# Opening stages of a two-layer graph network: edge rows copied in memory, node stage reordered

## What was changed

In `start`, x is loaded in pieces of 112 and of 13 partitions. `src` and the edge type are no longer loaded whole into SBUF: the edge rows of the 768 whole tiles are copied from the inputs to `edges` by transfers from memory to memory, and each row gets 16 more words, the first `dst` of the next tile among them. `nodes0` has no gathers of neighbour rows. Normalizing is done two blocks ahead of the copies rather than for all blocks first; the four counting tables are made two and two; the store of block numbers goes through a transpose on TensorE and stands ahead of the third key store; the last items are worked out inside `edges0`.

```diff
 KW = 4
+PITCH = KW * P + 16
...
             for c in range(0, NB, CHUNK):
-                act.dma_start(net.x[0:NODES, c:c + CHUNK, :],
-                              x[c * NODES:(c + CHUNK) * NODES, :].rearrange("(b p) d -> p b d", p=NODES))\
-                    .then_inc(x_loaded, 16)
+                for p in (slice(0, EVEN), slice(EVEN, NODES)):
+                    act.dma_start(net.x[p, c:c + CHUNK, :],
+                                  x[c * NODES:(c + CHUNK) * NODES, :].rearrange("(b p) d -> p b d", p=NODES)[p, :, :])\
+                        .then_inc(x_loaded, 16)
...
-                sp.dma_start(raw[:, 0:full, k, :],
-                             v[0:body].rearrange("(j p e) -> p j e", p=P, e=P)).then_inc(loaded, 16)
+                if k == 0:
+                    sp.dma_start(raw[:, 0:full, k, :],
+                                 v[0:body].rearrange("(j p e) -> p j e", p=P, e=P)).then_inc(loaded, 16)
...
-            sp.wait_ge(loaded, 16 * 14)
-            sp.dma_start(net.edges.rearrange("(j p) c -> p j c", p=P),
-                         raw[:, :, :, :].rearrange("p j k e -> p j (k e)")).then_inc(kept, 16)
-            sp.wait_ge(kept, 16)
+            whole = full * P
+            for k, name in enumerate(("src", "edge_type_5", "dst")):
+                at = (k + 1) % 3
+                sp.dma_start(net.edges[0:whole, at * P:(at + 1) * P],
+                             a[name][0:body].rearrange("(t e) -> t e", e=P)).then_inc(kept, 16)
+            v = a["dst"]
+            for first, last in ((1, 1 + 47 * 16), (1 + 47 * 16, whole)):
+                sp.dma_start(net.edges[first:last, 3 * P:4 * P],
+                             v[first * P - 1:last * P - 1].rearrange("(t e) -> t e", e=P)).then_inc(kept, 16)
+            with nc.allow_non_contiguous_dma(reason="the first words of the next tile"):
+                for first, last in ((0, whole), (whole, whole + rows - 1)):
+                    sp.dma_start(net.edges[first:last, KW * P:PITCH],
+                                 v[(first + 1) * P:(last + 1) * P].rearrange("(t e) -> t e", e=P)[:, 0:PITCH - KW * P])\
+                        .then_inc(kept, 16)
...
+                sp.wait_ge(loaded, 16 * 12)
...
+            sp.wait_ge(kept, 16 * 11)
...
-        pool.wait_ge(self.next_ready, 1)
-        for j in range(L1.cols):
-            pool.indirect_dma_start(net.next1[:, j, :], None, net.edges.rearrange("t (k e) -> (t k) e", k=KW),
-                                    bass.IndirectOffsetOnAxis(ap=self.next_i[:, j:j + 1], axis=0))\
-                .then_inc(self.next_gathered, 16)
...
-            for k in range(2):
-                sp.dma_start(self.block_rows[k].rearrange("(j p) -> p j", p=P), self.which_i[:, k, :])\
-                    .then_inc(self.stored, 16)
+        sp.dma_start(self.block_rows.rearrange("(k e) -> k e", e=P), self.which_i[:, :]).then_inc(self.rows_kept, 16)
+        sp.wait_ge(self.rows_kept, 16)
...
+    def turn_which(self, pe):
+        pe.wait_ge(self.which_ready, 1)
+        pe.transpose(self.net.psum[0:2 * L1.cols, 3 * BANK + 3 * P:4 * BANK],
+                     self.which[:, :, :].rearrange("p a j -> p (a j)"), self.net.ident[:, :])\
+            .then_inc(self.blocks_turned, 1)
...
             it.load(sp)
-            it.turn_blocks(sp)
             for c in range(NB // SPLIT):
+                if c == 2:
+                    it.turn_blocks(sp)
...
             split(0)
+            it.take_blocks(dve)
+            it.mark(dve, 2, it.found_ends)
+            it.mark(dve, 3, it.found_ends)
             split(1)
+            it.bounds(dve)
             split(2)
             it.derive(dve)
             split(3)
             it.take(dve)
             split(4)
-            it.last_items(dve)
...
-            normalize(act, net, net.h, net.x, ACT.Relu, scale_ready, 1, normed)
+            act.wait_ge(scale_ready, 2)
...
+            normal(0)
+            normal(1)
...
             def evacuate(b):
+                if b + 2 < NB:
+                    normal(b + 2)
...
             for b in range(SPLIT):
                 project(b)
-            it.heaps(pe)
+            it.heaps(pe, 0)
             for b in range(SPLIT, NB + 1):
                 project(b)
+                if b == 2 * SPLIT + 2:
+                    it.turn_which(pe)
+                if b == 3 * SPLIT:
+                    it.heaps(pe, 1)
...
-            pieces = it.derive(dve)
+            pieces = chain(it.last_items(dve), it.derive(dve))
```

More of the change, by code:

```diff
@@ L12 @@
 from contextlib import ExitStack
+from itertools import chain
 import numpy as np
@@ L81 @@
 CHUNK = NB // 5
+EVEN = 112
 BUFS = 4
@@ L173, in build @@
         net.psum = ctx.enter_context(nc.psum_tensor("psum", [P, 8 * BANK], F32))
-        net.edges = nc.dram_tensor("edges", [TPAD, KW * P], I32).ap()
+        net.edges = nc.dram_tensor("edges", [TPAD, PITCH], I32).ap()
         net.local_rows = nc.dram_tensor("local_rows", [L0.cols * P * P], F16).ap()
@@ L229, in build @@
                 net.blocks0 = held0("blocks0", [1, L0.cols * P], I32)
-                net.own1 = held0("own1", [P, L1.cols, KW, P], I32)
-                net.next1 = held0("next1", [P, L1.cols, P], I32)
+                net.own1 = held0("own1", [P, L1.cols, PITCH], I32)
                 net.base1 = held0("base1", [P, L1.cols], F32)
+                net.bounds = held0("bounds", [P, 2, NB], F32)
                 q0 = held0("q0", [P, NB * 3 * D], BF16)
@@ L335, in _ @@
                              v[E - rest:E].rearrange("(p e) -> p e", p=1)).then_inc(loaded, 16)
-            sp.wait_ge(loaded, 16 * 14)
-            sp.dma_start(net.edges.rearrange("(j p) c -> p j c", p=P),
-                         raw[:, :, :, :].rearrange("p j k e -> p j (k e)")).then_inc(kept, 16)
-            sp.wait_ge(kept, 16)
+            whole = full * P
[12 more added lines that the diff above has]
+                        .then_inc(kept, 16)
+                at = whole + rows
+                sp.dma_start(net.edges[at - 1:at, KW * P:PITCH],
+                             v[at * P:at * P + PITCH - KW * P].rearrange("(t e) -> t e", t=1)).then_inc(kept, 16)
+                sp.wait_ge(loaded, 16 * 12)
+                sp.dma_start(net.edges[whole:TPAD, 0:KW * P],
+                             raw[:, full, :, :].rearrange("p k e -> p (k e)")).then_inc(kept, 16)
+                sp.dma_start(net.edges[0:1, 3 * P:4 * P], raw[0:1, 0, 3, :]).then_inc(kept, 16)
+                sp.dma_start(net.edges[at:TPAD, KW * P:PITCH], raw[rows:P, full, 0, P - PITCH + KW * P:P])\
+                    .then_inc(kept, 16)
+            sp.wait_ge(kept, 16 * 11)
         @block.vector
         def _(dve):
-            dve.wait_ge(loaded, 16 * 14)
+            dve.wait_ge(loaded, 16 * 12)
             dve.wait_ge(padded, 4)
@@ L350, in _ @@
             dve.tensor_scalar(net.flag[:, :], ps[0:1, 0:1], 0.0, None, ALU.is_gt)
-            dve.wait_ge(x_loaded, 16 * 6)
+            dve.wait_ge(x_loaded, 16 * 11)
             for b in range(NB):
@@ L417, in sweep @@
                     done = t + T if moving else t
-                    edge = net.edges[cols(t, 1), :]
+                    edge = net.edges[cols(t, 1), 0:KW * P]
                     settle(pool, passed_pool)
@@ L449, in _ @@
                     sweep(t, True)
-                pool.dma_start(net.edges[0:T, :],
-                               sorted_[0:T * words, :].rearrange("(t w) a -> t (w a)", w=words)).then_inc(final, 16)
-                pool.wait_ge(final, 16)
+                by_tile = sorted_[0:T * words, :].rearrange("(t w) a -> t (w a)", w=words)
+                pool.dma_start(net.edges[0:T, 0:words], by_tile).then_inc(final, 16)
+                pool.dma_start(net.edges[0:T - 1, words:PITCH], by_tile[1:T, 0:PITCH - words]).then_inc(final, 16)
+                pool.wait_ge(final, 32)
         @block.vector
@@ L590, in __init__ @@
         self.net, self.nc, self.ctx = net, nc, ctx
[L591 to L597, removed]
+        (self.loaded, self.v_done, self.found, self.summed, self.heaped, self.prefixed, self.located,
+         self.blocks_ready, self.gathered, self.own_gathered, self.floats_done, self.rows_ready,
+         self.stored, self.got_blocks, self.made, self.turned, self.copied, self.found_ends,
+         self.which_ready, self.blocks_turned, self.rows_kept) = sems(
+            nc, "i0", "loaded", "vector_done", "found", "summed", "heaped", "prefixed", "located",
+            "blocks_ready", "gathered", "own_gathered", "floats", "rows_ready", "stored",
+            "got_blocks", "made", "turned", "copied", "found_ends", "which_ready",
+            "blocks_turned", "rows_kept")
         self.edge_dst = self.sb("edge_dst", [P, 2, JT], I32)
@@ L609, in __init__ @@
         self.tile_i = self.sb("tile_i", [P, 2, NB], I32)
-        self.next_f = self.sb("next_f", [P, L1.cols], F32)
-        self.next_i = self.sb("next_i", [P, L1.cols], I32)
         self.which = self.sb("which", [P, 2, L1.cols], F32)
```

(184 more changed lines are left out.)

## The computation

```python
h = relu(layernorm(x))
Q, K, V = h @ Wq, h @ Wk, h @ Wv                       # layer 0, 8 heads of 16
score = exp(clip((K[src] * Q[dst]).sum(-1) / 4, -5, 5))
h_attn = segment_sum(V[src] * score, dst) / (segment_sum(score, dst) + 1e-6)
x = x + layer0_rest(h, h_attn)                         # Wo, two layer norms, W1, W2
h = relu(layernorm(x))
for r in range(5):                                     # layer 1, one softmax per edge type
    logits = (h[dst] @ W_Q[r] * (h[src] @ W_K[r])).sum(-1) / 4 + attn_bias[r]
    attn = segment_softmax(logits, dst, where=edge_types == r)
    out = out + segment_sum(attn * (h[src] @ W_V[r]), dst)
return x + layernorm(out @ out_proj_w.T + out_proj_b + h) * ln_gamma + ln_beta
```

## The kernel as it stood

| what | value |
|---|---|
| median of three runs | 2627.43 us |
| profiled execution | 2633.79 us, span 2631.9 us |
| `start` | 0 to 40.3 us |
| `nodes0` | 40.3 to 118 us |
| busy share of the span: PE, DVE, ACT, POOL | 79%, 64%, 46%, 66% |
| DMA queue of the direct transfers (q1) | 190,218 packets, 140.94 MB |
| store of the edge rows, issue to landing | 10.5 us, 1792 KB |
| gathers of edge rows in `nodes0` (GpSimd) | 7 + 8 own rows, 8 neighbours, 1.25 us apart in the timeline |

### Profiler output for the unedited kernel

How to read it: one execution, slowest core, us unless ns; L and a number is a source line. 1 busy time by engine, 2 the same in 40 slices (tenths; PEclk the granted TensorE clock), 3 DMA queues, 4 the chain that set the end, 5 groups by cost and what they waited for, 6 DMA issues and landing times. The chain is left out here.

```text
span 2631.9 us, 54805 instructions
## 1 busy us (share of the span) xinstructions
PE 2066.1 (79%) x11784; PEld 1689.5 (64%) x11785; DVE 1673.5 (64%) x3742; ACT 1202.4 (46%) x3809; POOL 1726.8 (66%) x1795
## 2 busy tenths in 40 slices
PE   2389989999999999976484777777778877778774
PEld 1188888988899999975243555555555555555543
DVE  3476765444444444446685777777777777777764
ACT  2244444444444444425663445444444454444453
POOL 1477777777777777740007777777777777777771
PEclk9655555555555555558696667767777677777776
DMA  3544444444444444462399766666666666666651
GB/s 86 147 126 124 123 122 120 130 129 130 129 130 129 129 129 129 130 117 21 115 332 302 198 160 157 157 159 159 159 155 160 160 157 160 157 160 158 156 122 36
DMA packets 278674, 378.97 MB, mean 144 GB/s; under 512 B 70988, under 2 KB 216169, under 8 KB 278619
## 3 DMA queue, kind: packets, MB, share of 16 engines
q0 software_dynamic: 84816, 235.59, 34.4%
q1 hardware_dynamic: 190218, 140.94, 20.0%
q10 hardware_dynamic: 3588, 1.84, 0.3%
HBM read 320.87 MB, written 57.33 MB: 144 GB/s over the span
## 5 line engine op out<-in xcount | busy, mean ns | idle before, releaser
L1879 POOL DMA_INDIRECT kv_<-kv,idx_ x912 | 878.5, 963 | 478.3 <-issue 264.7
L1193 POOL DMA_INDIRECT kv<-kv,idx x808 | 794.1, 983 | 278.8 <-issue 238.4
L1313 PE MATMUL psum<-msg,oh 128*128 128x128 f32 x1616 | 616.8, 485 | 43.0 <-issue 42.0
L2274 PE MATMUL psum<-q,oht_ 128*128 x2736 | 363.9, 257 | 214.1 <-DVE prod_ L2107 188.2
L2274 PEld LDWEIGHTS psum<-q,oht_ 128*128 128x128 bf16 x2736 | 263.2, 104 | 339.9 <-issue 275.9
L1313 PEld LDWEIGHTS psum<-msg,oh 128*128 128x128 f32 x1616 | 430.0, 325 | 66.6 <-issue 66.4
L1260 DVE TENSOR_TENSOR prod<-kv,psum 128x512 f32<-128x512 f32 x202 | 138.9, 688 | 469.7 <-DMA kv<-kv,idx 461.4
L1315 PEld LDWEIGHTS psum<-msg,oh 128*128 128x128 f32 x1616 | 435.0, 328 | 0.0
L2306 PE MATMUL psum<-msg_,oh_ 128*48 128x144 f32 x1824 | 349.7, 357 | 18.2 <-ACT oh_ L2058 14.5
L1315 PE MATMUL psum<-msg,oh 128*128 128x8 f32 x1616 | 346.8, 288 | 0.0
L1303 PE MATMUL psum<-q,oht 128*128 x2424 | 310.6, 298 | 35.8 <-DVE prod L1260 34.1
(11 more groups left out here) (325 smaller groups left out, 2412.3 us busy)
## 6 DMA issues: line engine op xcount, KB each, us to landing
rows_<-key_rows SPq DMA_DIRECT2D x228, 128.0 KB
rows<-local_rows SPq DMA_DIRECT2D x202, 128.0 KB, 3.4
table<-out_ SPq DMA_DIRECT2D x228, 78.8 KB
kv<-qkv SPq DMA_DIRECT2D x25, 660.0 KB
kv_<-kv,idx_ POOLq DMA_INDIRECT x912
kv<-kv,idx POOLq DMA_INDIRECT x808
q_parts<-q_parts SPq DMA_DIRECT2D x25, 480.0 KB
q<-q_parts SPq DMA_DIRECT2D x25, 480.0 KB, 8.9
```

Of the source, the lines that this page charges most:

```text
L1193: pool.indirect_dma_start(kv[:, s, i, :], None, net.kv0, bass.IndirectOffsetOnAxis(ap=idx[:, s, i:i + 1], axis=0))\
L1313: pe.matmul(net.psum[:, cols(blocks[i] * D, D)], oh[:, s, i, :], msg[:, s, i, 0:D], start=False, stop=False, skip_group_check=True)
L1879: pool.indirect_dma_start(kv[:, s, i, :], None, net.kv1, bass.IndirectOffsetOnAxis(ap=idx[:, s, i:i + 1], axis=0))\
L2274: last = pe.matmul(ps[:, i * D:(i + 1) * D], oht[:, o, i * P:(i + 1) * P], q1[:, cols(groups[i] * (3 * D) + part * D, D)], start=(part == ...
```

## On the chip

Run time went down by 1.7%.

The changed kernel takes 2582.52 us (median of four runs, 2575.05 to 2586.89) against 2627.65 us before (a median of four runs too): a ratio of 0.9829, interval 0.9806 to 0.9853, or 45.1 us less (39 to 51 us by the interval). That is more than the 31 us that were forecast, and just under the range of 2585 to 2608 us.

What follows compares the result with a forecast made beforehand. The prediction took the start of the first edge loop, 117.95 us before, as what counts. From 2627.4 us it took 27 for the node stage and 4 for the opening stage, giving 2596 us, range 2585 to 2608.

Steps and rivals of the forecast that it cites:

- the waits of 23.15 us and 9.73 us: Node stage: ScalarE's 23.15 us standstill for the key store and 9.73 us normalizing first, both on the path; not all returns.
- the tile numbers would come some 8 us earlier: Node stage: two marks fewer (2.8 us) and an earlier start of five TensorE blocks bring the tile numbers about 8 us earlier.
- The node stage was counted at 50 us: Node stage as a whole: about 50 us instead of 77.6, minus 27 us.
- the opening stage, minus 4 us: Opening stage: copies stop waiting for loads, x comes in evener pieces, but both share DMA engines; minus 4, several us either way.
- the last items leave 5 us: End of the node stage, 109.52 to 117.95 us: the last items leave it, saving 5 us.
- the neighbour gathers were hidden: Node stage: the eight neighbour gathers, 10 us of GpSimd, were hidden.
- The later stages: First edge loop, second node stage and second edge loop: they keep their work, so their time should stay.
- The forecast's slower case: Opening stage: five copies queue one after another at 10.5 us, adding some 40 us; about 2640 us in all; chance of slower 0.03.

## Looking back

### Why the prediction was too cautious

**The main cause.** The kernel is 45.1 us faster because the first edge loop starts 44.1 us earlier (73.89 instead of 117.95 us). Inside that, the largest single part is the store of block numbers. Put back as it was, ahead of the key stores and one word to a descriptor, it returned a ScalarE wait of 20.07 us and lengthened the node stage by 16.7 us. The loads of x were next: in pieces of 125 partitions again they lengthened the opening stage by 11.6 us.

**Where the forecast held.** It said that only the time to the start of the first edge loop counts, that the waits of 23.15 us and 9.73 us both lay on the path, and that the tile numbers would come some 8 us earlier within the stage. The first gather came 12.8 us after the stage's start instead of 20.8. With normalizing put back ahead of everything, it came 9 us later again and the stage was 9.0 us longer, since the counts on TensorE stand behind five projected blocks. The node stage was counted at 50 us and took 45.7, and it was the larger part of the gain, as forecast.

**The step that failed most: the opening stage, minus 4 us, measured minus 12.1.** It allowed several us either way and was off by 8. The reason given was that x and the copies share the DMA engines, as if those were full. They were not. Between 23 and 25 us, when 383 of 397 packets were on the queue that loads x, they were 0.36 busy and moved 101 GB/s; with x split in 112 and 13 partitions they moved 250 GB/s from 3 to 13 us. The split was the larger part by far: alone, on the kernel before, it shortened the stage by 9.15 us, while the copies without it shortened it by 0.5 us. With it they gave 3 us more, in a way that the forecast did not name: the statistics of x then wait for the edge arrays, and these are loaded by 16.7 us instead of 20.5 when two of the three are no longer loaded whole. By that low share, a piece of 125 partitions kept few DMA engines busy. The Trainium skill, "DMA: Bandwidth & Descriptors", section "Why a DMA increments its semaphore by 16 and not by 1", says that a transfer issued from SyncE or ScalarE runs on the largest number of engines up to 16 that divides the slowest dimension on both sides. By that rule 125 partitions go to 5 engines and 112 to 16. The trace agrees: a share of 0.36 in a stretch where 5 of 16 would be 0.31, though no view shows the engines one by one. The queue showed it too, for the five issues of x took 20.45 us before and the ten of after 8.63 us. Smaller pieces of 125 partitions each were not run, so it is this share that speaks for the partition count, and not the number of pieces, as the cause.

**The second step: the last items leave 5 us.** That is about VectorE's arithmetic alone (109.5 to 114.9 us). Before, its last split ended at about 109.5 us and the next stage began at 117.95, 8.4 us later, with the copy of its result to another tile issued at 114.96 us and waited for:

```profile
114.96 0.86 SPq L681 DMA_DIRECT2D pieces<-i_piece_i  x1
```

After, it was 0.9 us, from 73.0 to 73.89. So 7.5 us went, by the two traces; putting the last items back alone was not run. In the edge loop they cost nothing that can be seen: VectorE's idle time ahead of its products, ended by gathers of keys and values, was 453.4 us there after and 461.4 us before.

**The third step: the neighbour gathers were hidden.** That was so before, where they were issued by 91.0 us and VectorE worked on to 114.9 us. It is not so once the rest is short. With eight gathers of the same size put back into the changed kernel the node stage was 5.35 us longer, because the last one was issued by 73.33 us, when VectorE had finished, and its landing held the stage's end for another 5.8 us. A cost that is off the path before the change has to be judged against the path after it.

**The parts do not add up.** Put back one at a time, the block store (16.7 us), the normalizing (9.0), x (11.6) and the gathers (5.35) give 42.7 us, and with the last items' 7.5 us 50.2 us, where the two stages shrank by 44.1 us. A likely reason is that waits of different engines overlap, as the neighbour gathers did before; no two parts were put back together, so this is argued and not shown.

**The later stages.** The forecast left them unchanged, and in the one pair of profiles they are 15 us shorter. The first edge loop took from 1051.7 to 1059.2 us in the profiles of the changed kernel and of five variants with the same loop, and 1061.7 and 1063.4 us in two of the old code, both above all six. So most of its 10 us lies within what one profile to another differs by; whether some 2 us or more of it is real, from other contents of that loop, is left open. The medians, 45.1 us apart with an interval of 39 to 51 us, need little beyond the 44.1 us.

### What to carry to other kernels

When a load is slow, look at the busy share of the DMA engines before calling them full: at a share near a third, the partition count of the transfer is the first thing to try, and here 112 and 13 instead of 125 gave 9 to 12 us. A small store in the same queue as large ones is priced by what it holds up, not by its bytes. Work that is hidden before a change should be set against the length of the stage after it. Once the wait that set a stage is gone, look for what sets it next: here VectorE's statistics stood behind the edge arrays as soon as x was early.

### What was not expected of the hardware

The kernel before stores 8 KB of block numbers in two transfers of 4-byte words, waits for them and reads them back. They were issued at 62.46 us, and SyncE's next issue came at 77.05, 14.6 us later; as one transfer of 16 rows of 512 bytes it took from 47.40 to 51.73 us, 4.3 us, with gathers of edge rows beside it in both. The Trainium skill, "DMA: Bandwidth & Descriptors", section "Rules for kernel authors", says that a last dimension that is not contiguous becomes one descriptor for each element; the trace agrees with 2,133 packets under 512 bytes between 62 and 77 us.

This view is the DMA view of the kernel before in that stretch:

```profile
DMA packets 2386, 1.05 MB, mean 70 GB/s; under 512 B 2133, under 2 KB 2133, under 8 KB 2385
q1 hardware_dynamic: 2080, 0.01, 14.1%
```

The five copies from memory to memory of whole tiles were issued between 9.1 and 18.9 us, and from 13 to 18 us the DMA engines moved 248 GB/s. The forecast's slower case, five copies one after another at 10.5 us each, did not come.
